# First two key chunks of the first head group transposed on TensorE and copied by ScalarE, in a layernorm + attention + gated LoRA kernel

### What is the reference?

```python
xn = _layernorm(x, axis=-1)                       # x: (2, 4096, 4096)
x = x + attn(xn, Wq, Wo, kv_cache, block_table) + ffn(xn, W, b, A, B, gate_w, gate_b)

# attn: 32 query heads, 8 key/value heads, head size 128
q = _rope((xn @ Wq).reshape(B, S, 32, 128).transpose(0, 2, 1, 3))
blocks = kv_cache[block_table]                    # 512 blocks of 16 keys = 8192 keys
K, V = blocks[:, 0], blocks[:, 1]                 # each repeated for 4 query heads
attn = softmax(q @ K.T / sqrt(128));  out = (attn @ V) @ Wo

# ffn: x W^T + b, plus the LoRA term of the rank (8, 16, 32 or 64) that a gate picks per token
out + sel * weight                                # top-1 of softmax(x @ gate_w.T + gate_b)
```

### Which lines change?

Chunks 0 and 1 of group 0 take another way. TensorE transposes each in 16 pieces of 128x128 into a `p_sc` buffer (chunk 0 between the two halves of the first projection, chunk 1 after them), and ScalarE copies each in two halves into `KT`. VectorE's transpose and the small DMAs remain for the other 30 chunks. The gathers of keys 0 and 1 now go one behind the other, ahead of the values and of the second slab of Wq; the gathers of keys 2 and 3 wait for the TensorE transposes. The order of elements within a key row in the cache, and with it the view of `ktr` that the small DMAs read, is adapted. The spread of the gate's thresholds goes from tile 55 to tile 58.

```diff
+    ktr_part = ktr[:, :].rearrange("p (t b x) -> p t b x", t=8, b=4)
+    KT_key = KT[:, :].rearrange("p (c t i q) -> p c t q i", c=4, t=8, i=128)
+    p_key = [p_sc[c][:, :].bitcast(BF16) for c in range(2)]
...
+        def transpose_first_keys(c):
+            t.wait_ge(s_kr[c], 16)
+            keys = kraw[c][:, :].rearrange("p (t d q) -> p t q d", t=8, q=2)
+            for i in range(16):
+                tr = t.transpose(p_key[c][:, i * 128:(i + 1) * 128],
+                                 keys[:, i // 2, i % 2], idb[:, :])
+            tr.then_inc(s_kp, 1)
+
         for u in range(32):
             project(0, u)
         t.wait_ge(s_e0, 16)
         t.wait_ge(s_e1, 16)
+        transpose_first_keys(0)
         for u in range(32, 64):
             project(0, u)
+        transpose_first_keys(1)
...
-            if j % 4 == 0 and tt % 16 == 0:
-                t.wait_ge(s_kt[tt // 16], 256 * (h + 1))
+            if j == 0 and tt in (0, 1, 16):
+                t.wait_ge(s_kc, 2 if tt == 0 else 4)
+            elif j % 4 == 0 and tt % 16 == 0:
+                t.wait_ge(s_kt[tt // 16], 256 * (h + tt // 32))
...
-                if j == 31 and tt == 55:
+                if j == 31 and tt == 58:
                     threshold_spread()
...
+        for c in range(2):
+            for half in range(2):
+                s.copy(KT_key[:, c, 4 * half:4 * half + 4],
+                       p_key[c][:, half * 1024:(half + 1) * 1024
+                                ].rearrange("p (t q i) -> p t q i", t=4, q=2)
+                       )._wait_ge(s_kp, c + 1).then_inc(s_kc, 1)
...
         def transpose_k(h, c):
-            n = 4 * h + c
+            n = 4 * h + c - 2
             v.wait_ge(s_kr[c % 2], 16 * (2 * h + c // 2 + 1))
             if n > 0:
-                v.wait_ge(s_kt[(n - 1) % 4], 256 * ((n - 1) // 4 + 1))
+                v.wait_ge(s_kt[(c - 1) % 4], 256 * (h if c < 3 else h + 1))
...
-        transpose_k(0, 0)
         for half in range(2):
             rotate(0, half)
-        transpose_k(0, 1)
...
         gather_k(0, 0)
+        gather_k(0, 1)
         gather_v(0, 0)
         slab(1)
-        gather_k(0, 1)
         gather_v(0, 1)
-        g.wait_ge(s_tp, 1)
+        g.wait_ge(s_kp, 1)
         gather_k(0, 2)
-        g.wait_ge(s_tp, 2)
+        g.wait_ge(s_kp, 2)
         gather_k(0, 3)
...
-                        in_=ktr[32 * a:32 * (a + 1), b * 512:(b + 1) * 512
-                                ].rearrange("j (t x) -> j t x", t=8)
+                        in_=ktr_part[32 * a:32 * (a + 1), :, b]
                     ).then_inc(s_kt[c], 16)
...
-        for c in range(4):
+        for c in range(2, 4):
             place_k(0, c)
...
-    keys = kvc[:, 0].reshape(1024, 8, 8, 2, 4, 32).transpose(0, 1, 4, 2, 5, 3)
+    keys = kvc[:, 0].reshape(1024, 8, 8, 2, 128).transpose(0, 1, 2, 4, 3)
```

More of the change, by code:

```diff
@@ L85, in build @@
     s_kt = [sem(f"s_kt{i}") for i in range(4)]
-    s_tp = sem("s_tp")
+    s_tp, s_kp, s_kc = sem("s_tp"), sem("s_kp"), sem("s_kc")
     s_sc, s_ex, s_cx, s_ev = sem("s_sc"), sem("s_ex"), sem("s_cx"), sem("s_ev")
@@ L586, in gpsimd_program @@
             if j % 4 == 1 and h < 7:
-                g.wait_ge(s_tp, 4 * h + 3)
+                g.wait_ge(s_tp, 4 * h + 1)
                 gather_k(h + 1, 0)
-                g.wait_ge(s_tp, 4 * h + 4)
+                g.wait_ge(s_tp, 4 * h + 2)
                 gather_k(h + 1, 1)
@@ L593, in gpsimd_program @@
                 gather_v(h + 1, 0)
-                g.wait_ge(s_tp, 4 * h + 5)
+                g.wait_ge(s_tp, 4 * h + 3)
                 gather_k(h + 1, 2)
@@ L597, in gpsimd_program @@
                 gather_v(h + 1, 1)
-                g.wait_ge(s_tp, 4 * h + 6)
+                g.wait_ge(s_tp, 4 * h + 4)
                 gather_k(h + 1, 3)
@@ L650, in place_k @@
         def place_k(h, c):
-            sy.wait_ge(s_tp, 4 * h + c + 1)
+            sy.wait_ge(s_tp, 4 * h + c - 1)
             for a in range(4):
```

### Where does the old version spend its time?

The page is one execution under the profiler, slowest core; times in us unless marked ns, Lnnn a source line. Parts: engine busy times, 40 slices in busy tenths (PEclk is TensorE's granted clock), DMA queues, the critical chain, the costliest instruction groups (busy, mean ns, idle before and its releaser), DMA issues.

```text
span 3355.6 us, 36510 instructions; the slowest of 8 cores (3324.8 to 3355.6 us)
## 1 busy us (share of the span) xinstructions
PE 3249.8 (97%) x14573; PEld 1461.3 (44%) x14865; DVE 2133.2 (64%) x1590; ACT 2209.6 (66%) x2225; POOL 169.5 (5%) x173
## 2 busy tenths in 40 slices
PE   4799999999999999999999999999999999999999
PEld 3344444444444444444444444444444444444444
DVE  6478988888898888888888888888811101110111
ACT  6579999999999999999999999999800000000000
POOL 0000100010010001001001000100000000000000
PEclk8789999999999999999999999999999999999999
DMA  9420330232042024004113300410276546655662
GB/s 266 62 38 19 54 54 16 35 66 39 16 68 40 19 46 74 16 16 79 32 24 50 63 16 19 79 27 19 41 183 129 121 85 130 129 100 101 130 126 58
DMA packets 191010, 225.35 MB, mean 67 GB/s; under 512 B 145392, under 2 KB 146040, under 8 KB 175992
## 3 DMA queue, kind: packets, MB, share of 16 engines
q0 software_dynamic: 23824, 135.80, 24.3%
q1 hardware_dynamic: 167016, 87.19, 9.6%
HBM read 316.78 MB, written 25.17 MB: 102 GB/s over the span
## 4 chain that ended last, share of the span: by engine, by line
PE 90%; ACT 5%; issue 2%; DVE 1%; SPq 1%; DMA 1%; DVEq 0%; another core or an unknown queue 0%
PE p_sc L328 13%; PE p_sc L225 13%; PE p_ctx L238 13%; PE p_ctx L240 13%; PE p_sc L228 12%; PE p_q L205 11%; PE p_q L328 7%; PE p_ctx L328 6%; ACT ex L384 1%; SPq L654 1%; ACT raw L366 1%; ACT recip L374 1%; ACT p_sc L371 1%; PE p_sc L248 1%; PE p_sc L246 1%
## 5 line engine op out<-in xcount | busy, mean ns | idle before, releaser
L384 ACT ACTIVATE ex<-p_sc 128x1024 bf16<-128x1024 f32 x2048 | 2067.9, 1025 | 173.8 <-PE p_sc L228 93.9
L487 DVE TENSOR_TENSOR acc<-acc,pair 128x2048 f32<-128x2048 f32 x480 | 1096.6, 2285 | 3.3
L225 PE MATMUL p_sc<-qt,KT 128*128 128x512 bf16 x2009 | 770.6, 384 | 38.3 <-DMA KT<-ktr 17.3
L516 DVE TENSOR_TENSOR pair<-ex 128x2048 bf16<-128x2048 bf16 x480 | 586.2, 1221 | 338.6 <-ACT ex L384 334.0
L228 PE MATMUL p_sc<-qt,KT 128*128 128x512 bf16 x2006 | 768.6, 383 | 3.5 <-ACT recip L374 1.3
L238 PE MATMUL p_ctx<-ex,V 128*128 128x512 bf16 x2008 | 768.3, 383 | 2.7 <-ACT ex L384 0.3
L240 PE MATMUL p_ctx<-ex,V 128*128 128x512 bf16 x2003 | 766.2, 383 | 2.1
L205 PE MATMUL p_q<-xnT,wq_t 128*128 128x512 bf16 x2069 | 758.7, 383 | 2.4
L549 DVE TENSOR_TENSOR KT<-p_sc,xin 128x512 f32<-128x512 f32 x32 | 22.1, 692 | 657.7 <-PE p_sc L328 655.7
L225 PEld LDWEIGHTS p_sc<-qt,KT 128*128 128x128 bf16 x2048 | 201.6, 98 | 318.6 <-issue 42.4
L205 PEld LDWEIGHTS p_q<-xnT,wq_t 128*128 128x128 bf16 x2112 | 208.2, 99 | 254.3 <-issue 21.8
(11 more groups left out here) (102 smaller groups left out, 1747.6 us busy)
## 6 DMA issues: line engine op xcount, KB each, us to landing
wq_t<-wq POOLq DMA_DIRECT2D x33, 1024.0 KB, 8.0
xr<-x SPq DMA_DIRECT2D x16, 1024.0 KB, 9.4
KT<-ktr SPq DMA_DIRECT2D x512, 32.0 KB
xin<-x SPq DMA_DIRECT2D x64, 256.0 KB, 10.6
out<-KT SPq DMA_DIRECT2D x64, 256.0 KB, 10.6
wq_t<-wf POOLq DMA_DIRECT2D x13, 1024.0 KB, 9.4
V<-wo POOLq DMA_DIRECT2D x13, 1024.0 KB, 10.2
wq_t<-wo POOLq DMA_DIRECT2D x13, 1024.0 KB, 11.1
```

Of the source, the lines that this page charges most:

```text
L225: m0 = t.matmul(p_sc[i % 2][:, 0:512], kt, q[:, 0:512], start=True, stop=True)
L384: s.activation(ex[:, e:e + R], p_sc[i % 2][:, :], AF.Exp, scale=ISQ)._wait_ge(s_sc, i + 1).then_inc(s_ex, 1)
L487: v.tensor_add(acc[:, :], acc[:, :], pair[g % 3][:, :])._wait_ge(s_pr, 8 + 16 * j + g + 1).then_inc(s_ac, 1)
L516: v.tensor_add(pair[g % 3][:, :], e01, e23)._wait_ge(s_ex, TILE[j, 4 * g + 3] + 1).then_inc(s_pr, 1)
```

### How fast was the old version?

| | |
|---|---|
| time, median of 3 runs (lowest to highest) | 3335.67 us (3334.1 to 3335.89) |
| the profiled execution: time, span of its slowest core (core 2) | 3357.13 us, 3355.6 us |
| spans of cores 0 to 7 in it | 3332.4, 3327.7, 3355.6, 3354.3, 3326.1, 3330.7, 3330.3, 3324.8 us |
| mean granted TensorE clock of cores 0 to 7 | 0.988, 0.996, 0.982, 0.983, 0.992, 0.992, 0.993, 0.997 |
| busy on core 2: PE, ACT, DVE, POOL | 97%, 66%, 64%, 5% |
| chain that ended last | PE 90%, ACT 5%, issue 2%, DVE 1%, SP queue 1%, DMA 1% |

### What was predicted before the run?

TensorE, busy 97% of the span, was taken as the bound; 5.8 us (2.2 on core 7), 6.5 to 6.8 us and 1 to 2 us summed to 10 to 14 us gained, giving 3324.5 us, range 3317 to 3332 us.

### What happened to the run time?

New time over old: 0.9947, so faster.

The changed kernel takes 3317.24 us (median of 5 runs, lowest 3316.97) against 3335.52 us: a ratio of 0.9947, 95% interval 0.9935 to 0.996, or 18.3 us less. In the profiled execution its cores span 3312.5 to 3315.6 us. One run that a disturbed clock lengthened is left out of the ratio, and so are such runs of the experiments.

The account below looks back on a forecast made before the run.

Parts of the forecast that it names:

- The first wait, before tile 0: TensorE's wait for keys before tile 0 of head 0: shrinks by 5.8 us on core 2, 2.2 us on core 7.
- The second wait, before tile 16: TensorE's wait for keys before tile 16 of head 0: goes whole, a gain of 6.5 to 6.8 us.
- The slow clock: Slow matmuls of 0.59 us after the wait before tile 16 of head 0: estimated to give back 1 to 2 us.
- The sum, 10 to 14 us by core: Total gain from both shortened waits for keys in head 0 and the recovered clock: 10 to 14 us, by core.
- Chunk 2 should not become the new wait: VectorE reaches chunk 2's transpose near 109 us, its DMAs take 10 us, and tile 32 comes near 126 us.
- The spread at tile 58: Moving the spread of the gate's thresholds gains nothing: the 3.6 us wait belongs to the transpose at tile 50, which stays.
- The strongest way to the other side: Denser work at the start puts one more low-clock stretch on the slowest core: about 3345 us; slower was given 0.04.

Follow-up runs that it names:

- the gathers held: The kernel before, with gathers of values 0 and 1 and the second slab of Wq held until chunk 0 is placed; 3341.6 us, ratio 1.0014.

### Why was the prediction right, and by how much it was short?

The main cause of the 18.3 us is that scores no longer wait for key placements (the 16 small DMAs that put a chunk of 16 key tiles into `KT`) which run beside the gathers of keys and values and the 1 MB loads of Wq. The change takes both such placements away: TensorE's two waits for `KT`, 13.3 to 18.2 us together by core, are gone in the trace after. The gains of the two chunks do not add up. With chunk 0 alone on TensorE the kernel took 3325.5 us, 11.0 us less than the 3336.5 us of the kernel before in the same session; with chunk 1 alone it took 3342.6 us, 6.1 us more. Whichever chunk is left on the small DMAs meets the gathers and a load of Wq and needs 33 or 38 us, where the same 16 DMAs needed 12 us with both held back. In the kernel after, chunks 2 and 3 are transposed at 110 us and later on core 0, behind the last gather (landed at 102.9 us) and the load of Wq behind it (108.7 us), and were placed in 12 and 14 us.

- **"The first wait, before tile 0, shrinks from 10.5 to about 4.7 us."** Held in kind: the queries' rotation sets the start of tile 0. Tile 0 came earlier by 6.6 us on core 0 and 3.0 us on core 7, where the same reckoning gives 4.8 and 2.2 us. The transposes were over-priced: 16 of them took 1.06 us and not 1.7 us. Those that gave the price, 32 in 3.27 us on core 2, ran back to back but at a mean granted clock of 0.57; the new ones ran at 1.00. Two times 0.6 us covers most of the difference on core 0 and all of it on core 7. The copies took 1.2 us each, not 1.0, and cost nothing.
- **"The second wait, before tile 16, goes whole: 6.5 to 6.8 us."** It did: 5.9 us on core 0, 7.8 us on core 5, 6.5 us on core 7.
- **"The slow clock gives back 1 to 2 us."** This is the term that was mis-sized. Behind the second wait it was worth 1.4 us on core 0, 2.3 us on core 5, 1.7 us on core 7 (tile 16 to tile 32 went to 20.7 us). That part is shown by a run: with extra matmuls in both waits of the kernel before, those in the second one filled it, the granted clock behind it was 1.00 in place of 0.50 on core 5, and that stretch took 20.7 us as well. But the clock also fell behind the first wait, and I had not counted it. Tile 0 to tile 16 without the wait took 19.5 us on core 0 and 16.6 us after: 2.9 us more (0.9 us on core 5, 0.6 us on core 7). While the second wait stood, this loss was hidden in it, since the placement set the start of tile 16. Once the wait was gone it counted in full. In sum the clock was worth 2.3 to 4.3 us. For the part behind the first wait that is read from the granted clock (0.63 in 97 to 107 us on core 0, 0.86 on core 5) and not shown by a run: the extra matmuls ended 4.1 us before the keys came there, and the clock fell all the same.
- **The sum, 10 to 14 us by core.** Its terms add up to 9.7 to 14.6 us. It was 16.8 us on core 0 and 17.9 us on core 5 at tile 32, and 11.8 us on core 7. A second thing was left out: the metric is the slowest core, and the cores with the longest waits were the last. In the profile before head 31 began latest on cores 5 and 6 (2336.9 and 2336.6 us), with 18.2 and 18.1 us of waits, and earliest on cores 1 and 7 (2331.1 us), with 13.3 and 13.4 us. The six cores that ran no stretch at 0.81 in the profile before (0, 1 and 4 to 7) spanned 3324.8 to 3332.4 us; the same six span 3312.5 to 3315.3 us after. Their mean fell by 14.6 us and their slowest by 17.1 us. I had put the point, 11 us of gain, near the middle of the cores; it belonged at the long end. The measured 3317.24 us lies 0.2 us inside the low end of the range, 3317 us: the mechanism was right, but the clock's term and the choice of core were both short, and that the range still held the time was luck.
- **"Chunk 2 should not become the new wait."** Right: its transpose started at 110 us on core 0 (forecast 109), its placement took 12 us (forecast 10), and no wait stands at tile 32. It held because the gathers and the load of Wq are over by then, on core 0 by 1.5 us, which I had not argued; that part was luck. The price itself, 16 issues of 0.61 us, was the median of a row in which one issue took 8.06 us: alone all 16 issues took 0.6 to 0.7 us, and beside the large transfers a few took 2 to 9 us each. With chunk 0 alone on TensorE, chunk 1's DMAs show what the same placement does a little earlier: 33 us.
- **"The spread at tile 58 brings nothing."** Right: with the spread back at tile 55 the ratio was 0.9943 (0.9914 to 0.9972) against 0.9947. That interval is too wide to rule out 1 or 2 us; the traces show no wait at the spread in either place, and the 3.6 us wait of the transpose at tile 50 in both.
- **The strongest way to the other side, a low clock on the slowest core.** It did not come in the profiled execution. The mean clock of every core there is 0.993 or more. The stretch at 0.81 that cores 2 and 3 had in the profile before was not seen in the profile after; what brings it was not tested. These two cores ended 27 and 25 us behind the median of the rest, not 24 us as the forecast of 3345 us had it.

The Trainium skill, "TensorE: Matmul & The Clock Gate", Part 1, says that the slow state is the default and that activity releases it. The trace agrees: 13 matmuls in 4 us behind the wait, 20 when TensorE had work before. The Trainium skill, "DMA: Bandwidth & Descriptors", in "Queues, rings and completion order", says that each DMA engine takes turns between the queues that it has work for, packet by packet. The trace agrees in so far as the 16 DMAs took 12 us alone and 33 to 38 us beside the gathers and the load of Wq. That the turns are the mechanism is argued here and not shown: no run changed the size of a packet, and the time was lost in a few of SyncE's issues, of 2 to 9 us each.

### What carries over to other kernels?

- A wait for small DMAs is not priced by their count times the time to issue one. Ask which large transfers are in flight at the same time: here the same 16 DMAs took 12 us or 38 us. Look at the longest issue of the row and not only at the median. Moving one such transfer off the path can lengthen the next, so try the parts alone before you believe that their gains add up.
- When a standstill of TensorE goes, look at the work between two waits as well. It can run at the low clock unseen, because the next wait absorbs it; its gain comes only when the last wait of the chain goes too.
- Where the metric is the slowest core, take each wait from the core with the longest, not from the mean.

### What did the runs show that I had not expected?

- Freeing a buffer earlier can make a kernel slower: with chunk 1 alone on TensorE three gathers were issued from 87.3 us on and not behind the placement of chunk 0, and the wait before tile 0 grew from 9.5 us to 27.7 us on core 0. That the early gathers are the reason was not tested by themselves.
- The placements beside the large transfers ended 3 to 5 us after the last of these had landed (all on core 0): in the kernel before at 95.7 us after 90.6 us for chunk 0 and at 121.1 us after 118.2 us for chunk 1, at 112.2 us after 108.5 us with chunk 0 alone on TensorE, at 114.0 us after 110.3 us with chunk 1 alone, at 124.1 us after 120.2 us with the gathers held.
- Cores 0, 5 and 7 differed by 5.8 us in when head 31 began before, and by 0.5 us after. The 5.8 us stood at tile 32 already, where they were at 139.8 to 145.6 us, so the spread came from the stretch with the placements and their waits, not from the heads after it.
- The last stretch, from the last exponential to the end, took 920.1 to 922.2 us on the cores of both kernels, and head 31 73.5 to 74.9 us, without relation to the change. Differences of 1 to 3 us on single cores are therefore not to be read as effects.
